# First attention in head pairs: 64-row score tiles, 64-column value tiles, O kept transposed

**Profiler page.** How to read it: one execution, slowest core, us unless ns; L and a number is a source line. 1 busy time by engine, 2 the same in 40 slices (tenths; PEclk the granted TensorE clock), 3 DMA queues, 4 the chain that set the end, 5 groups by cost and what they waited for, 6 DMA issues and landing times. The chain is left out here.

```text
span 3005.3 us, 59527 instructions
## 1 busy us (share of the span) xinstructions
PE 2551.4 (85%) x18758; PEld 2045.9 (68%) x18758; DVE 1806.3 (60%) x5571; ACT 1271.9 (42%) x3319; POOL 603.3 (20%) x782
## 2 busy tenths in 40 slices
PE   6089999999999978979999999999620699999970
PEld 5068888788888867966777777777410588888860
DVE  4067777777777755535666666666561365555534
ACT  3034444444444424535777777777300233333310
POOL 0011111111111116003333333333107100000017
PEclk9589999999999988988999999999755799999985
DMA  5300000000000004420000000000102222222213
GB/s 161 138 25 17 14 17 13 19 13 15 17 14 17 13 5 127 140 71 15 25 19 19 19 19 19 19 20 18 43 0 75 82 70 70 70 74 82 66 36 109
DMA packets 109226, 135.52 MB, mean 45 GB/s; under 512 B 12500, under 2 KB 96508, under 8 KB 109052
## 3 DMA queue, kind: packets, MB, share of 16 engines
q1 hardware_dynamic: 96864, 114.86, 12.6%
q0 software_dynamic: 12288, 19.72, 2.3%
HBM read 96.82 MB, written 37.68 MB: 45 GB/s over the span
## 5 line engine op out<-in xcount | busy, mean ns | idle before, releaser
L388 ACT ACTIVATE a_prob<-a_prob,a_low 100x461 f32<-100x461 f32 x256 | 174.2, 680 | 587.0 <-DVE a_low L718 587.0
L1980 DVE CUSTOM_DVE_ANT_0 a_prob<-a_scores,a_mask 100x361 f32<-100x361 f32 x512 | 251.5, 528 | 93.0 <-PE a_scores L1868 74.7
L1704 ACT ACTIVATE a_prob<-a_prob,a_low 100x361 f32<-100x361 f32 x512 | 301.1, 590 | 10.3 <-DVE a_low L1980 10.3
L1884 PEld LDWEIGHTS a_pt<-ident,a_prob 100*121 100x121 f32 x1536 | 185.2, 186 | 139.3 <-issue 95.6
L586 PEld LDWEIGHTS a_o<-a_V,a_PT 116*100 116x100 f32 x2048 | 219.6, 170 | 84.5 <-issue 84.4
L1720 ACT ACTIVATE a_PT<-a_pt 121x600 f32<-121x600 f32 x256 | 172.0, 672 | 174.9 <-PE a_pt L1884 171.3
L568 PE MATMUL a_scores<-a_KT,a_QT 128*100 128x461 f32 x512 | 240.1, 550 | 0.2 <-DVE a_low L718 0.2
L1884 PE MATMUL a_pt<-ident,a_prob 100*121 100x100 f32 x1536 | 229.2, 285 | 1.6 <-ACT a_PT L1720 1.5
L1868 PE MATMUL a_scores<-a_KT,a_QT 32*100 32x361 f32 x1024 | 221.5, 510 | 5.5 <-POOL a_KT L1596 4.8
L586 PE MATMUL a_o<-a_V,a_PT 116*100 116x64 f32 x2048 | 218.5, 251 | 0.0
L718 DVE CUSTOM_DVE_ANT_0 a_prob<-a_scores,a_mask 100x461 f32<-100x461 f32 x256 | 163.1, 637 | 89.9 <-PE a_scores L568 75.0
(11 more groups left out here) (316 smaller groups left out, 6959.5 us busy)
## 6 DMA issues: line engine op xcount, KB each, us to landing
a_ctx_in<-in_ctx SPq DMA_DIRECT2D x64, 256.0 KB, 2.7
e_rows<-disp SPq DMA_DIRECT2D x24, 500.0 KB
eout<-e_y SPq DMA_DIRECT2D x96, 125.0 KB
raw_up<-in_W SPq DMA_DIRECT2D x8, 1024.0 KB, 10.2
raw_down<-in_W SPq DMA_DIRECT2D x8, 1024.0 KB, 5.3
raw_up<-in_pre SPq DMA_DIRECT2D x8, 1024.0 KB, 10.3
raw_gate<-in_gate SPq DMA_DIRECT2D x8, 1024.0 KB, 12.4
raw_down<-in_post SPq DMA_DIRECT2D x8, 1024.0 KB, 14.8
```

The lines of the kernel that those rows point to most:

```text
L388: nc.scalar.activation(prob[:, h % 4, 0:SK0], prob[:, h % 4, 0:SK0], ACT.Exp, bias=low[:, h % 4:h % 4 + 1], scale=-1.0, accum_out=rsum[:, ...
L1704: nc.scalar.activation(prob[:, k % 8, 0:SC], prob[:, k % 8, 0:SC], ACT.Exp, bias=low[:, k % 8:k % 8 + 1], scale=-1.0, accum_out=rsum[:, tu ...
L1884: last = nc.tensor.transpose(pt_ps[:KC1, r, c * S:(c + 1) * S], prob[:, k % 8, c * KC1:(c + 1) * KC1], ident[:S, :S])
L1980: v.tensor_tensor_reduce(out=prob[:, k % 8, 0:SC], in0=scores_ps[SCORE_BANK[k]][:S, 0:SC], in1=mask[:, turn_of, :], scale=1.0, scalar=FLT_ ...
```

**Old kernel.**

| what | value |
|---|---|
| time, median of 3 (lowest to highest) | 3009.67 us (3003.7 to 3011.57) |
| the profiled execution: its own time, its span | 3007.08 us, 3005.3 us |
| TensorE (PE) busy over the span | 2551.4 us (85%) |
| VectorE (DVE), ScalarE (ACT), GpSimd (POOL) busy | 1806.3, 1271.9, 603.3 us |
| stretch 400 to 700 us, in the first attention: PE, DVE, ACT, POOL busy of 300 us | 300.00, 224.97, 130.81, 41.30 us |
| granted TensorE clock in that stretch (share of full) | 1.00 |
| first attention's second batch starts; its last scatter is issued | 156 us; 1125.67 us |

**Task.**

```python
xn = layernorm(x, ln_x_g, ln_x_b)           # context, 32 x 361 x 256
ln = layernorm(latents, ln_l_g, ln_l_b)     # 32 x 100 x 256
q = ln @ Wq                                 # 256 -> 8 heads x 64
kv_in = jnp.concatenate([xn, ln], axis=1)   # 461 rows
k, v = jnp.split(kv_in @ Wkv, 2, axis=-1)
sim = jnp.einsum('bhid,bhjd->bhij', q * scale, k) * scale
sim = jnp.where(full_mask[:, None, None, :], sim, max_neg)
attn = jax.nn.softmax(sim, axis=-1)
out = jnp.einsum('bhij,bhjd->bhid', attn, v)
out = out.transpose(0, 2, 1, 3).reshape(b, m, INNER) @ Wo
return layernorm(out, ln_o_g, ln_o_b)
```

**Modification.** The scores of a pair of heads run as two matmuls on 64 rows each, the upper and the lower half of the array, without the zeros in Q. The product with V holds V in 64 columns (116 x 64) and streams the 100 transposed probabilities, two heads into the two halves of the output's rows, so O comes out transposed. The sums' inverses are spread by GpSimd, transposed by TensorE, evicted by ScalarE, and multiplied into O on VectorE. The probabilities of a pair are evicted together, by ScalarE alone. Layer norm of the inputs runs two batches ahead instead of one, the routing choice two batches behind, and the front's parts are in other steps. GpSimd adds the output norm's bias to X ahead of time. Core of the diff:

```diff
-        QT = sb("QT", [P, 2, M0T, 2, S])
+        QT = sb("QT", [P, 2, M0T, S])
-        PT = sb("PT", [KC0, 2, NC0, S])
+        PT = sb("PT", [KC0, 2, 2, NC0 * S])
-        pt_ps = [pb(f"pt{i}", [P, NC0, P]) for i in range(2)]
+        pt_ps = pb("pt", [P, 2, 512])
...
+                def spread_sums(b):
+                    wait(pool, rT_done, b)
+                    wait_apart(pool, sums_inverted, b + 1, pool_tally)
+                    nc.gpsimd.tensor_copy(rinv[:, :].rearrange("p (h d) -> p h d", h=H0), rinv8[:, :, None].broadcast_to([S, H0, HD0])).then_inc(rinv_ready, 1)
...
+                def rT_evacuate(b):
+                    wait(act, OT_ready, b)
+                    act.wait_ge(rT_done, b + 1)
+                    nc.scalar.activation(RT[:, :], rT_ps, ACT.Copy).then_inc(RT_ready, 1)
...
+                def pT_evacuate(b, s):
+                    wait(act, pv_done, PAIRS * b + s - 1)
+                    act.wait_ge(pT_done, PAIRS * b + s + 1)
+                    nc.scalar.activation(PT[:, s % 2, :, :], pt_ps[:KC0, :, 0:NC0 * S], ACT.Copy).then_inc(PT_ready, 1)
...
-                    mm(scores_ps[h % 2][:S, 0:SK0], QT[:, turn_of, h // 2, h % 2, :], KT[:, turn_of, h // 2, :],
-                       start=True, stop=True).then_inc(scores_done, 1)
+                    for r in range(2):
+                        rows = slice(r * HD0, (r + 1) * HD0)
+                        wait(pe, masked, H0 * b + 2 * s + r - 1)
+                        mm(scores_ps[r][:S, 0:SK0], QT[rows, turn_of, s, :], KT[rows, turn_of, s, :],
+                           start=True, stop=True).then_inc(scores_done, 1)
...
-                    for j in range(NC0):
-                        last = mm(o_ps[:S, h * HD0:(h + 1) * HD0], PT[:, h % 2, j, :], V[:, turn_of, j, h * HD0:(h + 1) * HD0],
-                                  start=(j == 0), stop=(j == NC0 - 1))
+                    for j in range(NC0):
+                        for r in range(2):
+                            h = 2 * s + r
+                            last = mm(o_ps[r * HD0:(r + 1) * HD0, s * S:(s + 1) * S], V[:, turn_of, j, h * HD0:(h + 1) * HD0],
+                                      PT[:, s % 2, r, j * S:(j + 1) * S], start=(j == 0), stop=(j == NC0 - 1))
...
+                def r_transposes(b):
+                    pe.wait_ge(rinv_ready, b + 1)
                     wait(pe, dest_ready, b)
                     for m in range(M0T):
+                        last = nc.tensor.transpose(rT_ps[:, m * S:(m + 1) * S], rinv[:, m * P:(m + 1) * P], ident[:S, :S])
+                    last.then_inc(rT_done, 1)
...
                 def body(b, turn_of):                      # TensorE
                     for h in range(H0):
+                        if h % 2 == 0:
+                            transposes(b, h // 2)
+                        else:
+                            score_of_pair(b, turn_of, h // 2 + 2)
+                        if h in (2, 4, 6):
+                            weigh(b, turn_of, h // 2 - 1)
+                        if is_at_least(b, 1):
+                            tail_step(b - 1, 1 - turn_of, h)   # 0: last pair's weigh; 1: r_transposes; 3: project; 6, 7: routing
+                        if is_within(b + 1):
+                            front_step(b + 1, h)
+                        if h == 0 and is_at_least(b, 2):
+                            positions(b - 2)
...
                 def body(b, turn_of):                      # VectorE
                     for h in range(H0):
+                        if h == 0:
                             v_evacuate(b, turn_of, 3)
+                        if is_at_least(b, 1):
                             tail_step(b - 1, 1 - turn_of, h)   # 0: invert_sums; 2: normalise; 4: y_stats
+                        if is_at_least(b, 2):
+                            route_step(b - 2, h)               # 0: choose; 1: place (sets dest_ready)
+                        if is_within(b + 1):
+                            front_step(b + 1, 1 - turn_of, h)
+                        if is_within(b + 2):
+                            prep_step(b + 2, h)                # 4: prep_first; 5, 6, 7
+                        if is_at_least(b, 1):
+                            tail_late(b - 1, h)                # 4: add_y; 5: make_t
+                        if h % 2:
+                            minima_of_pair(b, turn_of, h // 2 + 2)
```

More of the change, by code:

```diff
@@ L84, in load_part @@
     sp.dma_start(dst[:, :, :], src.rearrange("(c p) n -> p c n", p=P)).then_inc(done, 16)
[L87 to L94, removed]
 def attention_0(nc, con, res, a):
@@ L149, in attention_0 @@
         rsum = sb("rsum", [S, 2, H0])
-        rinv = sb("rinv", [S, H0])
-        PT = sb("PT", [KC0, 2, NC0, S])
-        On = sb("On", [S, I0])
+        rinv8 = sb("rinv8", [S, H0])
+        rinv = sb("rinv", [S, I0])
+        PT = sb("PT", [KC0, 2, 2, NC0 * S])
+        RT = sb("RT", [P, M0T * S])
         OT = sb("OT", [P, M0T, S])
@@ L220, in attention_0 @@
         pT_done = sem("pT_done")
[L221 to L224, removed]
+        PT_ready = sem("PT_ready")
+        pv_done = sem("pv_done")
+        sums_inverted = sem("sums_inverted")
+        rinv_ready = sem("rinv_ready")
+        rT_done = sem("rT_done")
+        RT_ready = sem("RT_ready")
         OT_ready = sem("OT_ready")
+        lat_read = sem("lat_read")
+        b_added = sem("b_added")
         y_done = sem("y_done")
@@ L242, in attention_0 @@
         N_TABLES = 6
-        K_BANK = (0, 0, 0, 1)
-        V_BANK = (1, 1, 1, 0)
+        PAIRS = H0 // 2
+        K_BANK = (1, 0, 1, 0)
+        V_BANK = (1, 0, 1, 0)
         SE0 = SK0 + SK0 % 2
@@ L249, in three_terms, with every_batch, is_at_least, is_within @@
             return ((high, right_high), (high, right_low), (low, right_high))
[L251 to L255, removed]
+        def every_batch(engine, body):
+            body(0, 0)
+            body(1, 1)
+            with engine.Fori(1, B // 2 - 1) as pair:
+                body(2 * pair, 0)
+                body(2 * pair + 1, 1)
+            body(B - 2, 0)
+            body(B - 1, 1)
+        def is_at_least(b, n):
+            return not isinstance(b, int) or b >= n
+        def is_within(b):
+            return not isinstance(b, int) or b < B
         with nc.Block() as block:
@@ L342, in scatter, with body @@
                                                  in_=t_row[:, :], in_offset=None).then_inc(scattered, 16)
[L344 to L354, removed]
+                def body(b, turn_of):
+                    if is_at_least(b, 1):
+                        spread_sums(b - 1)
+                    if is_at_least(b, 2):
+                        scatter(b - 2)
+                    if is_at_least(b, 1):
+                        o_scale(b - 1)
+                    if is_within(b + 2):
+                        prep(b + 2)
+                    if is_at_least(b, 1):
+                        t_scale(b - 1)
+                    if is_within(b + 2):
+                        prep_lat(b + 2)
+                        add_out_b(b + 2)
+                    if is_at_least(b, 1):
+                        keep_t(b - 1)
+                for b in range(2):
+                    prep(b)
+                    prep_lat(b)
+                pool.wait_ge(tables_in, 16 * N_TABLES)
+                for b in range(2):
+                    add_out_b(b)
+                every_batch(pool, body)
+                spread_sums(B - 1)
+                scatter(B - 2)
+                o_scale(B - 1)
+                t_scale(B - 1)
+                keep_t(B - 1)
+                scatter(B - 1)
                 pool.wait_ge(scattered, 16 * B)
@@ L407, in front_step @@
                 def front_step(b, turn_of, h):
+                    if h == 1:
+                        kvT_evacuate(b)
                     if h == 2:
-                        kvT_evacuate(b)
+                        kvT_round(b)
+                    if h == 3:
+                        k_evacuate(b, turn_of, 0)
                     if h == 4:
-                        k_evacuate(b, turn_of, 0)
+                        k_evacuate(b, turn_of, 1)
                     if h == 5:
-                        k_evacuate(b, turn_of, 1)
@@ L414, in front_step, with tail_step @@
-                    if h == 7:
[L415 to L420, removed]
+                        k_evacuate(b, turn_of, 2)
+                        k_evacuate(b, turn_of, 3)
+                def tail_step(b, h):
+                    if h == 2:
+                        rT_evacuate(b)
+                    if h == 7:
                         tT_evacuate(b)
-                    if h == 6:
-                        route(b)
@@ L439, in body @@
-                        if not is_first(b) and h > 2:
-                            tail_step(b - 1, h)
+                        if is_within(b + 1):
+                            front_step(b + 1, 1 - turn_of, h)
+                        if is_at_least(b, 1):
+                            tail_step(b - 1, h)
```

(214 more changed lines are left out.)

136 lines of the change are left out of this document (40 added, 96 removed).

**Outcome.** Run time went up by 0.97%.

The changed kernel takes 3038.66 us (median of 4 runs, 3030.17 to 3040.64) against 3008.1 us in the runs of before beside it: ratio 1.0097, 95% interval 1.0073 to 1.0121. It is slower by 1%, where 2875 us was forecast. The profiled execution took 3030.17 us, its span is 3028.3 us.

What follows compares the result with a forecast made beforehand. TensorE was taken to bound the first attention: 31 batches each 4.7 us shorter save 146 us, 13 are given back at batch 0's halt, 3010 - 133 = 2877, rounded to 2875 us; range 2815 to 2935.

Steps and rivals of the forecast that it cites:

- a batch of 26.0 us: First attention: TensorE's floor of 24.2 us, 1.3 us of idle at place and some half a microsecond of other waits.
- TensorE sets the batch: First attention, 400 to 700 us: TensorE busy for all 300 us at the full clock, VectorE with a quarter free.
- the change takes work from TensorE: First attention, each batch: 16 score passes save 3.1 us and 64 passes of the V product save 3.4 us.
- a floor of 24.2 us a batch: First attention: TensorE's work per batch after the savings on score passes and V product, from about 30.7 us.
- the price of one matmul: First attention: busy time over count, 467 ns a score pass falling to 276, 105 ns a V pass falling to 52.
- The forecast price of a V pass after the change: V product of the first attention: 52 ns a pass, estimated from 26 ns in 32-column tiles with half as many tiles.
- The wait for place: Step 1, transposes of the inverse sums: place takes 2.4 us, a pair of scores covers 1.1, 1.3 us idle.
- the other waits: First attention, each batch: some half a microsecond of waits besides the one for place.
- The halt of batch 0 for the third context load: Input norm two batches ahead halts batch 0 halfway; half a batch moves behind the load's wait, 13 us given back.
- The strongest way to slower: 64-row and 64-column tiles don't overlap, TensorE's work stays, stalls and half batch add: about 3065 us; slower had chance 0.05.

**Why the prediction was wrong.**

The forecast was 2875 us, from a batch of 26.0 us in the first attention instead of 30.7; the measured batch is 31.29 us (30.79 before) and the time 3038.66 us. The main cause of the slower time: in each batch TensorE waits 1.5 us, and in most a second time for 0.67, for one chain of work on VectorE, and the clock then falls to half for several microseconds in many batches. With both waits covered (TensorE waits only until VectorE has read the routing positions, and the next batch's queries run ahead of V's product) the kernel took 2932.68 us: 106 us below the changed kernel and 77 below the kernel before. That is still 58 us above the forecast, because less work was taken from TensorE than was reckoned. Of the 5.3 us by which the measured batch exceeds the forecast one, 3.3 are this work, 1.6 the half clock and 0.4 longer waits.

- That TensorE sets the batch was right: it was busy for all 300 us of a stretch before, and for 296 of 300 with the waits covered.
- That the change takes work from TensorE was right, but the size was wrong: a floor of 24.2 us a batch was predicted, and the changed kernel at the full clock has 29.65 - 2.17 = 27.5 us of work, 3.3 us more. The step that failed is the price of one matmul as busy time of its group over its count (467 ns a score pass, 105 ns a V pass), the rule stated with the profile before. Matmuls of different groups overlap, so these prices add up to more than the time: in one batch of 30.8 us the TensorE groups of the kernel before sum to 45 us. From one start to the next a score pass took 386 ns and a V pass 86 before, 242 and 53 after: 2.3 and 2.1 us a batch, not 3.1 and 3.4. The forecast price of a V pass after the change, 52 ns, was right; the one before it was too high. And 1.1 us were given back, which the sum left out: transposes of probabilities in rows of eight cost 100 ns instead of 77, 0.7 us, and the other groups together 0.4 us more, most of it in the products for K; why, no run shows. On the kernel with the waits covered, 128-row scores cost 38 us and V products in one half 72 us, 1.26 and 2.49 us a batch. The Trainium skill's page "Perfetto Trace Analysis", section "Identifying the Most-Contended Engine", says that the busy share of matmuls is no good measure of how close a kernel is to the peak, because matmuls are pipelined; of the price of one group it says nothing. That they overlap, this trace shows: 45 us of groups in 30.8.
- The wait for place (VectorE's step that works out where rows are scattered to) was forecast at 1.3 us and measured at 1.50, the other waits were put at 0.5 and measured at 0.67 in a batch at the full clock. These sizes were right, but they were read as one wait and a remainder, where they are one chain: with the wait on place shortened to the read of the positions the time stayed at 3038.12 us, since TensorE then waited 1.6 us for the normalised O. Queries put ahead of that wait alone gave 2975.12 us.
- What the sum left out, at nothing and without a reason, is the clock. A batch takes 29.65 us at the full clock and 31.29 on average, so the half-clock stretches cost 1.64 us a batch, some 50 us; 99 us at half the clock in 820 us agree. They stand behind the waits, they fell from 99 to 31 us when one wait was covered and to none when both were, with the same tiles. When the first wait was only moved to the second they stayed (113 us). Why one batch falls and the next one with the same waits does not, these runs leave open. The Trainium skill's page "TensorE: Matmul & The Clock Gate", section "A second HAM failure mode: psum-queue depth-cycling", tells of a kernel whose TensorE idles briefly between groups so often that its clock swings between the two levels; this trace agrees, with 18 falls between 170 and 990 us and no wait there longer than 1.5 us.
- The halt of batch 0 for the third context load was right in its mechanism and too large: 13 us forecast, 7.6 us in the trace when batch 0 was let through first, 0.7 of them from a load that ended earlier. The time then was 3031.54 us, and its interval overlaps that of the changed kernel.

The account of a batch: 30.79 before; 27.98 with the waits covered; 1.67 more with them at the full clock; 1.64 more for the half clock; 31.29. Over 31 batches the difference of 0.50 makes 15.5 us, with 7.6 at the start 23 us, as the spans of the two profiled executions differ (3028.3 and 3005.3). That the two sums meet so closely is partly chance: the last scatter of the first attention is only 17 us later, and the number of falls of the clock differs between executions.

The strongest way to slower, tiles that don't overlap, was not the one that came: overlap is there, 52 ns a V pass in the two halves against 93 in one. A chance of 0.05 for slower was too small, because no rival priced idle TensorE time by what it does to the clock.

**What to carry to other kernels.**

Price a matmul by the distance from its start to the next one's start, and check that the prices of all groups add up to the stretch. When an engine that was never idle gets less work, follow each in-order chain on the other engines through the new order of steps: a wait taken away at its first line comes back at the next one, unless independent work is put in front of it. The waits of about two microseconds a batch cost here 1.67 us by themselves and 1.64 more through TensorE's clock, so a schedule that keeps TensorE fed was worth twice its waits.

**What the runs showed of the hardware.**

- Two waits of 1.50 and 0.67 us, with 1.2 us of work between them, were enough for the granted clock to fall from 1.00 to 0.50 for 6.8 us. The same waits a batch later left it at 1.00: not every such pair lets it fall.
- With one wait of 1.5 us a batch the clock fell 9 times in 820 us (31 us at half clock), each time within 0.6 us behind the wait; with 1.50 and 0.67 us 18 times (99 us), with 0.3 and 1.6 us 20 times (113 us), and with 0.34 us never.
- Two heads in the two column halves ran at 52 ns a pass of 100 columns and 93 ns in one half, a factor of 1.8 with the start and end of each group of 16; within a group two passes start every 86 ns against one. Score passes on 64 rows ran at 238 ns and on 128 rows at 367, a factor of 1.5.
